# Making the table of tiles with experts on eight partitions

**Profiler page.** How to read it: one execution, slowest core, us unless ns; L and a number is a source line. 1 busy time by engine, 2 the same in 40 slices (tenths; PEclk the granted TensorE clock), 3 DMA queues, 4 the chain that set the end, 5 groups by cost and what they waited for, 6 DMA issues and landing times.

```text
span 807.3 us, 29395 instructions
## 1 busy us (share of the span) xinstructions
PE 705.0 (87%) x7309; PEld 616.9 (76%) x7310; DVE 599.3 (74%) x1925; ACT 593.1 (73%) x1571; POOL 569.4 (71%) x704
## 2 busy tenths in 40 slices
PE   3599989989899898998989995299999999999994
PEld 1477777777777777777777774199999999999993
DVE  1478999989999899898998994565666565655552
ACT  3468888888888888888888883177777776777762
POOL 5635777777778777787777745267878778778685
PEclk9999999999999999999999996599999999999997
DMA  2956646455464554645546551245445445444452
GB/s 69 216 152 166 185 135 160 111 147 133 123 169 103 147 142 117 161 112 141 152 117 154 159 135 44 63 61 68 63 61 72 62 66 69 62 69 66 62 68 31
DMA packets 109764, 88.68 MB, mean 110 GB/s; under 512 B 12440, under 2 KB 99104, under 8 KB 109728
## 3 DMA queue, kind: packets, MB, share of 16 engines
q1 hardware_dynamic: 85056, 68.95, 33.1%
q0 software_dynamic: 24096, 19.03, 17.0%
q10 hardware_dynamic: 576, 0.27, 0.1%
HBM read 51.87 MB, written 36.32 MB: 109 GB/s over the span
## 4 chain that ended last, share of the span: by engine, by line
PE 58%; DVE 14%; issue 12%; DMA 5%; ACT 5%; POOL 3%; DVEq 1%; SPq 1%; POOLq 1%; ACTq 0%
PE psO L950 8%; PE psS L1078 7%; PE psT L1078 6%; PE psQ L1090 6%; PE psR L1090 6%; PE psT L935 5%; DVE pT L777 5%; PE psQ L981 4%; PE psS L926 4%; ACT ex L603 3%; DMA out<-yw,xr 3%; PE psR L988 2%; DVE onehot L812 2%; PE psR L1017 2%; PE psR L1008 2%
## 5 line engine op out<-in xcount | busy, mean ns | idle before, releaser
L583 POOL DMA_INDIRECT out<-yw,xr x136 | 211.6, 1556 | 78.9 <-DVE yw L900 37.6
L603 ACT ACTIVATE ex<-psS,nmax 128x256 f32<-128x256 f32 x512 | 215.0, 472 | 62.2 <-DVE nmax L742 53.5
L742 DVE TENSOR_REDUCE nmax<-psS 128x2 f32<-128x512 f32 x256 | 174.7, 683 | 52.7 <-PE psS L926 52.4
L534 POOL DMA_INDIRECT routed_rows<-rows,posi x128 | 127.3, 994 | 74.5 <-DVE posi L785 42.6
L777 DVE TENSOR_TENSOR pT<-psT,adjT 128x512 f32<-128x512 f32 x256 | 173.2, 676 | 0.3 <-PE psT L935 0.2
L935 PE MATMUL psT<-ident,ex 128*128 128x128 f32 x1024 | 154.7, 273 | 0.0
L888 DVE TENSOR_SCALAR hT<-psT,b1T 128x128 f32<-128x128 f32 x272 | 83.0, 346 | 94.5 <-PE psT L1078 78.0
L935 PEld LDWEIGHTS psT<-ident,ex 128*128 128x128 f32 x1024 | 120.7, 141 | 3.6
L926 PE MATMUL psS<-kp,qp 96*128 96x256 bf16 x512 | 99.1, 274 | 13.2 <-DMA kp<-qk_parts 11.8
L694 ACT ACTIVATE hT<-psS,b1T 128x128 f32<-128x128 f32 x272 | 84.0, 359 | 14.5 <-issue 11.9
L950 PE MATMUL psO<-pT,vaug 128*32 128x128 f32 x2048 | 82.9, 280 | 11.6 <-DVE pT L777 11.5
(11 more groups left out here) (136 smaller groups left out, 1211.7 us busy)
## 6 DMA issues: line engine op xcount, KB each, us to landing
qk_parts<-parts SPq DMA_DIRECT2D x32, 384.0 KB, 2.7
xr<-routed_rows SPq DMA_DIRECT2D x136, 65.0 KB, 1.9
adj_in<-in_adj SPq DMA_DIRECT2D x32, 256.0 KB, 3.3
qp<-qk_parts SPq DMA_DIRECT2D x32, 192.0 KB
kp<-qk_parts SPq DMA_DIRECT2D x32, 192.0 KB
xin<-in_x SPq DMA_DIRECT2D x32, 128.0 KB, 3.3
qp<-qk_parts SPq DMA_DIRECT2D x32, 128.0 KB
kp<-qk_parts SPq DMA_DIRECT2D x32, 128.0 KB
```

The source lines that it names most:

```text
L534: g.indirect_dma_start(xs, bass.IndirectOffsetOnAxis(ap=posi[:, q, k:k + 1], axis=0), rows[:, q, c, s, :], None).then_inc(s_sc[q], DMA)
L583: g.indirect_dma_start(out, bass.IndirectOffsetOnAxis(ap=xr[:, v, D:D + 1].bitcast(U32), axis=0), yw[:, v, :], None, compute_op=ALU.add).t ...
L603: ins = s.activation(ex[:, m % 2, j * N:(j + 1) * N], psS[:, m % 2, j * N:(j + 1) * N], ACT.Exp, bias=nmax[:, m % 4, j:j + 1])
L742: v.tensor_reduce(nmax[:, (m + 2) % 4, :], psS[:, m % 2, :].rearrange("p (j k) -> p j k", j=2), AX.X, ALU.max, negate=True).then_inc(s_max, 1)
```

**Old kernel.**

| what | before |
|---|---|
| time, median of 3 runs (lowest to highest) | 809.78 us (809.49 to 810.67) |
| the profiled execution: its time, its span | 808.98 us, 807.3 us |
| busy share PE, DVE, ACT, POOL | 87%, 74%, 73%, 71% |
| chain that ended last: PE, DVE, issue, DMA | 58%, 14%, 12%, 5% |
| chain of waits near the start | on POOL from 17.51 us to 30.15 us, but for 0.7 us of issue |
| SyncE's wait for tab_row (L871) | 6.1 us, once |
| idle time of TensorE ahead of the second stage | 15.5 us, ended at 520.40 us |

**Task.**

```python
x = x + gnn(layernorm(x), adj)          # softmax(q k^T / 4 + log(adj + 1e-6)) v, Wo, bo
g = layernorm(x) @ Wg.T + bg            # 8192 x 8
top2, idx = top_k(g, 2); p = softmax(top2)
combine = sum(p[..., None] * one_hot(idx, 8))
for e in range(8):
    h = relu(xn @ W1[e].T + b1[e])      # 128 -> 512, xn = layernorm(x)
    out += combine[..., e] * (h @ W2[e].T + b2[e])
return x + out
```

**Modification.** Experts on partitions.

The tables of counts become 8 x 8 and 8 x 2. GpSimd makes two masks: e >= j, and e == j. The tile counts, multiplied by the masks and summed, give each partition its expert's running end and its own count. One comparison tells for each expert which tiles lie past its end. Two matmuls sum this over the eight partitions, once with ones (`te`) and once with the counts (`tw`). VectorE reads both from PSUM. The table of rows is made first and has a semaphore of its own, `s_row`, for which SyncE waits; the packed experts come last, with `s_tab`, for which the other engines wait.

```diff
-        cnt_i = sb("cnt_i", [P, E], I32)
...
-        past = pT[0:1, :, :].rearrange("p m t -> p (m t)")[:, 0:NTILES * E].rearrange("p (t e) -> p t e", e=E)
-        te = sb("te", [1, NTILES])
+        masks = sb("masks", [E, 2, E])
+        masked = sb("masked", [E, 2, E])
+        cols = sb("cols", [E, 2])
+        iota_t = sb("iota_t", [E, NTILES])
+        past = sb("past", [E, NTILES])
...
-            sp.wait_ge(s_tab, 1)
+            sp.wait_ge(s_row, 1)
             sp.wait_ge(s_padd, DMA * E)
             sp.wait_ge(s_sur, DMA)
...
+                link(g.memset(masks[:, :, :], 1.0))
+                link.count(g.affine_select(out=masks[:, 0, :], in_=masks[:, 0, :], compare_op=ALU.is_ge, fill=0.0,
+                                           base=0, pattern=[[-1, E]], channel_multiplier=1))
+                link.count(g.affine_select(out=masks[:, 1, :], in_=masks[:, 1, :], compare_op=ALU.is_equal, fill=0.0,
+                                           base=0, pattern=[[-1, E]], channel_multiplier=1))
                 link.after()
                 pool.sem_inc(s_late, 1)
...
-            link(v.tensor_tensor(ntile[:, :], base[:, :], ebase[:, :], ALU.subtract))
-            link(v.tensor_scalar(cnt_i[:, :], ntile[:, :], float(P - 1), None, ALU.add))
+            link(v.scalar_tensor_tensor(out=cnt_i[:, :], in0=base[0:E, :], scalar=float(P - 1), in1=ebase[0:E, :],
+                                        op0=ALU.add, op1=ALU.subtract))
             link(v.tensor_scalar(cnt_t[:, :], cnt_i[:, :], 7, None, ALU.arith_shift_right))
             link(v.tensor_copy(ntile[:, :], cnt_t[:, :]))
-            link(v.tensor_copy(endt[:, :], ntile[:, :]))
-            for e in range(1, E):
-                link(v.tensor_tensor(endt[:, e:e + 1], endt[:, e:e + 1], endt[:, e - 1:e], ALU.add))
-
-
-            link(v.tensor_tensor(past[:, :, :], iota_t[:, :].unsqueeze(2).broadcast_to([1, NTILES, E]),
-                                 endt[0:1, :].unsqueeze(1).broadcast_to([1, NTILES, E]), ALU.is_ge))
-            link(v.tensor_reduce(te[:, :], past[:, :, :], AX.X, ALU.add))
-            link(v.tensor_tensor(past[:, :, :], past[:, :, :],
-                                 ntile[0:1, :].unsqueeze(1).broadcast_to([1, NTILES, E]), ALU.mult))
-            link(v.tensor_reduce(tw[:, :], past[:, :, :], AX.X, ALU.add))
-            link(v.tensor_tensor(ta[:, :], iota_t[:, :], tw[:, :], ALU.subtract))
-            link(v.memset(tep[:, :], 0.0))
-            link(v.tensor_scalar(tep[:, 5:NTILES + 5], te[:, :], float(E - 1), None, ALU.min))
-            link(v.memset(packf[:, :], 0.0))
+            link(v.tensor_tensor(masked[:, :, :], masks[:, :, :], ntile[:, :].unsqueeze(1).broadcast_to([E, 2, E]),
+                                 ALU.mult))
+            link(v.tensor_reduce(cols[:, :], masked[:, :, :], AX.X, ALU.add))
+            v.tensor_scalar(past[:, :], iota_t[:, :], cols[:, 0:1], None, ALU.is_ge).then_inc(s_past, 1)
+            link.count(v.memset(tep[:, :], 0.0))
+            link.count(v.memset(packf[:, :], 0.0))
+
+            te, tw = psX[0:1, 0:NTILES], psX[0:1, N:N + NTILES]
+            dve.wait_ge(s_tt, 1)
+            link.count(v.tensor_tensor(ta[:, :], iota_t[0:1, :], tw, ALU.subtract))
+            link(v.tensor_scalar(tb[:, :], te, float(CAP), None, ALU.mult))
+            v.scalar_tensor_tensor(out=tab_row[:, :], in0=ta[:, :], scalar=float(P), in1=tb[:, :],
+                                   op0=ALU.mult, op1=ALU.add).then_inc(s_row, 1)
+            link.count(v.tensor_scalar(tab_first[:, :], tw, 1.0, None, ALU.add))
+            link(v.tensor_scalar(tep[:, 5:NTILES + 5], te, float(E - 1), None, ALU.min))
             for k in range(7):
                 link(v.scalar_tensor_tensor(out=packf[:, :], in0=tep[:, k:k + 4 * WORDS - 3:4], scalar=float(E ** k),
                                             in1=packf[:, :], op0=ALU.mult, op1=ALU.add))
-            link(v.tensor_copy(tab_e[:, :], packf[:, :]))
-            link(v.tensor_scalar(tab_first[:, :], tw[:, :], 1.0, None, ALU.add))
-            link(v.tensor_scalar(tb[:, :], te[:, :], float(CAP), None, ALU.mult))
-            v.scalar_tensor_tensor(out=tab_row[:, :], in0=ta[:, :], scalar=float(P), in1=tb[:, :],
-                                   op0=ALU.mult, op1=ALU.add).then_inc(s_tab, 1)
+            v.tensor_copy(tab_e[:, :], packf[:, :]).then_inc(s_tab, 1)
...
             batches(pe, body)
+            pe.wait_ge(s_past, 1)
+            pe.wait_ge(s_gin, NB)
+            t_.matmul(psX[0:1, 0:NTILES], masks[:, 0, 0:1], past[:, :], start=True, stop=True)
+            t_.matmul(psX[0:1, N:N + NTILES], cols[:, 1:2], past[:, :], start=True, stop=True).then_inc(s_tt, 1)
             pe.wait_ge(s_wl, DMA * 2 * E)
             pe.wait_ge(s_tab, 1)
```

More of the change, by code:

```diff
@@ L226, in adj_moe_kernel @@
         ebase = sb("ebase", [P, E])
-        cnt_i = sb("cnt_i", [P, E], I32)
[L228 to L231, removed]
-        past = pT[0:1, :, :].rearrange("p m t -> p (m t)")[:, 0:NTILES * E].rearrange("p (t e) -> p t e", e=E)
-        te = sb("te", [1, NTILES])
+        cnt_i = sb("cnt_i", [E, E], I32)
+        cnt_t = sb("cnt_t", [E, E], I32)
+        ntile = sb("ntile", [E, E])
+        masks = sb("masks", [E, 2, E])
[3 more added lines that the diff above has]
+        past = sb("past", [E, NTILES])
         tep = sb("tep", [1, 4 * WORDS + 3])
-        tw = sb("tw", [1, NTILES])
         ta = sb("ta", [1, NTILES])
@@ L311, in adj_moe_kernel @@
         s_sur = sem("s_sur")
+        s_past = sem("s_past")
+        s_tt = sem("s_tt")
+        s_row = sem("s_row")
         s_tab = sem("s_tab")
```

**Effect.** About level: a run takes 0.33% less time than it did.

The changed kernel takes 807.0 us (median of 7 runs, 806.47 to 808.75), the kernel before beside it 810.04 us (809.27 to 810.67). The ratio, estimated from all runs and not from the two medians (which lie 3.0 us apart), is 0.9967, with a 95% interval from 0.9955 to 0.9978: faster by 2.7 us, with 1.8 to 3.6 us as the bounds. Ten later runs of the changed kernel beside the experiments gave 0.9973 (0.9964 to 0.9983), which is 2.2 us faster (1.4 to 2.9 us).

The account below looks back on a forecast made before the run. Between the stages everything was taken to wait for the table, with TensorE not the bound; 4.0 us kept at the release less some 0.5 us for masks gave 3.5 us, 809.78 to 806.3 us, range 804.9 to 807.5.

Parts of the forecast that it names:

- The table: Between the stages: the new chain to the table of rows takes about 3.2 us, ending near 509.5; packed experts about 512.
- the two matmuls with their hand-overs: Inside the new chain to the table of rows: estimated at 0.7 us.
- The transfers: SyncE before the second stage: last padding store lands about 513.6 us, release moves from 517.6, keeping 4.0 us of 8.
- The masks: GpSimd at the start: one memset and two selects, 0.1 to 0.29 us each, cost some 0.5 us.
- The named rival: Second stage: TensorE's low clock some two tiles longer, with masks over 4 us: 810.5 us; slower by over 0.2%: chance 0.02.
- The sum: Whole kernel: 4.0 us kept against some 0.5 us for masks, net 3.5 us, 809.78 to 806.3 us.

**Why the prediction was right, and where its size was off.**

The forecast was 806.3 us, 3.5 us faster, with a range from 804.9 to 807.5 us; measured were 807.0 us and a ratio of 0.9967 (0.9955 to 0.9978), 2.7 us faster. Direction and mechanism held; one term of the sum was too large. That the time fell inside the range is in part luck: run again, the same kernel took 807.75 us (ratio 0.9973, 2.2 us faster).

**The main cause.** The first load of the second stage used to wait for the table of rows, and now it waits for the padding stores and the last graph's scatters to land in DRAM. It goes out 9.44 us after the last positions are cast, where it was 12.34 us. The release no longer hangs on the table: with 20 idle operations put on VectorE, which end the table 4.2 us later, the kernel took 807.44 us, within the scatter of the changed kernel (807.0 and 807.75 us). It hangs on the transfers: with three more scatters, waited for, it took 809.99 us, and the load went out 2.3 to 2.7 us later. In the trace of before these transfers had landed at 514.71 us, 2.9 us ahead of the table's end at 517.61 us, and 2.90 us is what the load gained. And the arithmetic on eight partitions is not needed for the gain: the old arithmetic with only the table of rows made first took 807.14 us, with its load at the same 9.44 us.

**The table.** The forecast was a table of rows 3.3 us after the cast and packed experts 5.8 us after it; measured were 3.36 and 5.78 us. Inside it one piece was too small: the two matmuls with their hand-overs were taken for 0.7 us, and from the end of the comparison to the first read of PSUM it is 1.15 us (508.63 to 509.78).

**The transfers: the step that was mis-sized.** The step said that the last padding store, issued near 510.5 us and landing 3.1 us later, releases SyncE at 513.6 us, 7.4 us after the cast, so that 4.0 us are kept. The release is at 515.88 us in the changed kernel's trace, 8.64 us after the cast, and 2.9 us were kept. Three parts make up the 1.2 us by which it comes later. The last store is issued 4.9 us after the cast (512.2 less 507.24), not 4.3 us: a row of the timeline that merges four stores says when the last issue ends, and the store starts 0.35 us ahead of that. It lands later than the median of four: SyncE's 3.1 us of waiting, from the end of its issues at 512.53 us, puts the landing near 515.6 us, and the semaphore event is at 515.68 us, 3.5 us after the issue. And the last scatter lands 0.2 us later still, 3.80 us after its issue; it was named but not priced. The trace of before would have given the size: its last store, issued at 511.1 us, landed 3.6 us later.

**The masks.** Forecast at 0.5 us near the start; they took 0.46 us, from 4.73 to 5.19 us between the memset of the padding and the store behind the constants. Whether these reach the second stage is not shown: the last graph's positions are cast anywhere from 506.17 to 507.74 us with the masks, and at 506.16 and 507.39 us without them.

**The way in which it could have become slower.** The named rival was a low clock for two tiles longer, which with the masks was to cost over 4 us, a price worked out from no row. The clock did come up later, at 5.3 us after TensorE's first matmul of the second stage instead of 4.7 us, but the first tiles paid little for it: in the chain of waits, the time from the first layer's first matmuls to the end of the first tile's second layer is 4.83 us after and 4.50 us before (520.12 to 524.95, 522.00 to 526.50), 0.3 us more.

**The sum.** In the first pair of traces 2.90 us kept less 0.46 us for the masks and 0.3 us for the clock give 2.1 us. From the first load to the end of the span it is 288.8 us before and 289.5 us after; of these 0.7 us the clock's 0.3 us are accounted for, and the other 0.4 us stay open. With them the traces give 1.7 us, at the edge of the first interval (1.8 to 3.6 us) and inside that of the later runs (1.4 to 2.9 us). The 0.7 us do not come from the masks or the two matmuls: the old arithmetic with only the table of rows made first has neither, and takes 289.4 us from its first load to the end.

**What to carry to other kernels.**

Where an engine waits for several things in turn, the list of waits names only the one that came last. A change that brings this one forward gains no more than the distance to the next, so that next landing is what has to be worked out, from its last issue and its slowest landing and not from a median. Here 511.1 us and 3.6 us, both in the trace of before, put it 2.9 us ahead of the table's end, and the first load gained 2.90 us. And before arithmetic is rebuilt to make a result earlier, try its order: here a split of one semaphore into two brought what the new tables, masks and matmuls brought.

**What the runs showed of the hardware.**

While many stores are under way, the last bytes and the landing are well apart. From 503 to 522 us in 40 slices, the DMA traffic of the changed kernel was (GB/s):

```profile
GB/s 88 53 0 140 0 0 140 0 70 70 0 0 0 192 229 95 185 161 159 223 140 146 147 11 12 0 0 0 0 0 15 125 0 127 13 66 75 18 123 0
```

A slice is 0.475 us. The stream ends with the 23rd, at about 513.9 us, and a trickle of 11 and 12 GB/s goes on to 514.9 us, yet the stores landed at 515.68 us and the last scatter at 515.88 us: 0.8 to 1 us without any traffic. The same view with three scatters added behind the last graph's, the last of them issued when the padding stores had landed:

```profile
GB/s 0 140 0 44 96 0 140 0 0 0 0 255 166 176 218 121 158 168 168 123 149 0 114 26 0 140 0 0 140 0 0 0 0 80 60 14 126 0 126 14
```

Here the last added scatter is issued at 514.82 us, its bytes move in the 29th slice (516.3 to 516.8 us), and it has landed at 517.11 us: of its 2.29 us some 1.5 us pass ahead of that slice, and 0.3 us behind it. The Trainium skill, page "DMA: Bandwidth & Descriptors", section "Anatomy of one DMA — SWDGE (gpsimd) path", puts the fixed cost of a DMA at about 2 us and most of that down to the write receipt from the target memory. The 2.29 us of this scatter agree with the total, but not with the split: most of them pass before the bytes move.

The landing of an indirect scatter varied with what else was under way: 3.80 and 3.40 us from issue to landing in the two traces of the changed kernel, 4.10 us with 20 idle operations ahead of the table, 2.3 us for those that were issued ahead of the padding stores, and 2.29 us where these had landed before it.
